# Mixture-of-experts stage: order of row loads, bias product and pair count around a group border

### Which function is being tuned?

```python
xn = _layernorm(x)                       # x: (32, 256, 128), 8192 tokens
return x + attention(xn) + ffn(xn)       # the change acts in ffn alone

def ffn(x):                              # 4 layers, 4 experts, top 2 of 4, H=128, F=512
    for l in range(4):
        x = _moe_layer(x, ...)
def _moe_layer(x, rw, rb, g, b, w1, b1, w2, b2):
    logits = einsum('bsh,he->bse', x, rw) + rb
    probs = softmax(logits); vals, idx = top_k(probs, 2); vals = vals / vals.sum(-1)
    xhat = (x - mean) * rsqrt(var + EPS)
    xe = xhat[None] * g + b
    h = gelu(einsum('ebsh,ehf->ebsf', xe, w1) + b1)
    y = einsum('ebsf,efh->ebsh', h, w2) + b2
    return sum over e of comb[b, s, e] * (x + y[e])
```

### Which lines change?

The group's reload and its first two row loads are issued in slot 17 of the phase before, rows first, instead of at slot 0 of the phase; in slots that prepare weights the bias product and its reader come after the router's product and its reader; the scalar engine's part of `prepare` comes ahead of the slot's gelus; the pair count, places, needs and plan each come one slot later.

```diff
     for s in range(NSLOTS + 4):
+        if (n := logits_at(s)) is not None:
+            reads["logits", n] = len(reads)
         if (w := prepare_at(s)) is not None:
             reads["offs", w] = len(reads)
-        if (n := logits_at(s)) is not None:
-            reads["logits", n] = len(reads)
-        if (q := route_at(s, 6)) is not None:
+        if (q := route_at(s, 7)) is not None:
             reads["counts", q] = len(reads)
...
             def load_stage(m):
                 g = m % 2
-                sp.wait_ge(scattered, 16 * GTILES * (m + 1))
                 sp.dma_start(stage[g][:], ...
...
-                if r == 0:
-                    sp.wait_ge(plan_ready, m + 1)
-                    load_stage(m)
-                    load_rows(n)
-                    load_rows(n + 1)
+                if s == 0 or r == 17 and m + 1 < NPHASES:
+                    first_of = 0 if s == 0 else (m + 1) * GROUPS_OF
+                    sp.wait_ge(plan_ready, phase(first_of) + 1)
+                    sp.wait_ge(scattered, 16 * GTILES * (phase(first_of) + 1))
+                    load_rows(first_of)
+                    load_rows(first_of + 1)
+                    load_stage(phase(first_of))
                 if k == 0 and phase(n + 2) == m:
                     load_rows(n + 2)
                 load_slot(s)
... scalar engine
+                    if (w := prepare_at(s)) is not None:
+                        prepare(w)
                     gelus(s)
...
-                    if (w := prepare_at(s)) is not None:
-                        prepare(w)
... vector engine
                     low(s)
-                    if (w := prepare_at(s)) is not None:
-                        prepare(w)
                 if (f := logits_at(s)) is not None:
                     take_logits(f)
                 if s < NSLOTS:
+                    if (w := prepare_at(s)) is not None:
+                        prepare(w)
...
-                    if (q := route_at(s, 6)) is not None:
+                    if (q := route_at(s, 7)) is not None:
                         route_places(q)
-                    if (q := route_at(s, 7)) is not None:
+                    if (q := route_at(s, 8)) is not None:
                         route_needs(q)
-                    if (q := route_at(s, 8)) is not None:
+                    if (q := route_at(s, 9)) is not None:
                         route_plan(q)
... tensor engine
                     up(s)
-                    if (w := prepare_at(s)) is not None:
-                        offsets(w)
...
                     route(f)
-                if s < NSLOTS and (q := route_at(s, 6)) is not None:
-                    count(q)
+                if s < NSLOTS:
+                    if (w := prepare_at(s)) is not None:
+                        offsets(w)
+                    if (q := route_at(s, 7)) is not None:
+                        count(q)
```

### What did one profiled run look like?

One profiled execution on the slowest core, in us unless ns is written; L12 is line 12 of the kernel. 1 busy time (PEld: TensorE's weight loads), 2 busy tenths in 40 slices (PEclk: granted clock), 3 DMA queues, 4 the chain that ended last, 5 costly groups with the idle time before them and its releaser, 6 DMA issues. The chain is left out here.

```text
span 4296.2 us, 85826 instructions
## 1 busy us (share of the span) xinstructions
PE 3827.4 (89%) x25410; PEld 2826.7 (66%) x25410; DVE 2750.4 (64%) x7247; ACT 2791.9 (65%) x6309; POOL 2094.2 (49%) x3037
## 2 busy tenths in 40 slices
PE   3479999999999999999999999298897987999977
PEld 2347777777777777777777777166676765766756
DVE  6646777777777777777777777364574654755521
ACT  3347777777777777777777777165564654656632
POOL 1106677776777776777767776420320302205220
PEclk8679999999999999999999999599998999999989
DMA  4370000000000000000000000455555456556546
GB/s 113 119 209 18 24 21 22 21 23 22 20 23 20 24 20 24 21 21 22 19 25 20 22 21 20 143 190 170 179 167 179 160 170 190 165 162 198 180 133 204
DMA packets 368349, 376.55 MB, mean 88 GB/s; under 512 B 37857, under 2 KB 326737, under 8 KB 368209
## 3 DMA queue, kind: packets, MB, share of 16 engines
q1 hardware_dynamic: 348352, 350.52, 26.9%
q0 software_dynamic: 10240, 22.04, 1.4%
q10 hardware_dynamic: 9616, 2.31, 0.3%
HBM read 286.37 MB, written 88.41 MB: 87 GB/s over the span
## 5 line engine op out<-in xcount | busy, mean ns | idle before, releaser
L1347 PE MATMUL psum<-at_qk 128*128 128x256 f32 (+1 forms) x2048 | 914.0, 528 | 6.4
L1085 DVE TENSOR_REDUCE at_nmax<-psum 128x2 f32<-128x256 f32 (+1 forms) x1024 | 562.6, 550 | 513.7 <-PE psum L1349 513.7
L1206 ACT ACTIVATE at_high<-psum 128x256 f16<-128x256 f32 (+1 forms) x1024 | 511.7, 500 | 370.5 <-PE psum L1364 370.5
L1197 ACT ACTIVATE at_prob<-psum,at_nmax 128x128 f32<-128x128 f32 (+1 forms) x2048 | 749.7, 426 | 2.8 <-DVE at_nmax L1085 2.7
L1093 DVE SCALAR_TENSOR_TENSOR at_low<-psum,at_high 128x256 f16<-128x256 f32 (+1 forms) x1024 | 567.2, 554 | 89.2 <-ACT at_high L1206 43.3
L1364 PEld LDWEIGHTS psum<-eye,at_prob 128*128 128x128 f32 x3072 | 367.7, 140 | 229.6 <-issue 126.9
L1364 PE MATMUL psum<-eye,at_prob 128*128 128x128 f32 x3072 | 502.7, 273 | 0.0
L1026 POOL TENSOR_TENSOR at_k_sin<-at_k_tok,sin 128x128 f32<-128x128 f32 x256 | 117.0, 457 | 759.7 <-ACT at_k_tok L1211 759.7
L1816 ACT ACTIVATE mo_yT<-psum,mo_wf 128x512 f32<-128x512 f32 x168 | 115.8, 689 | 441.2 <-PE psum L2186 441.2
L1756 POOL DMA_INDIRECT d_rows<-stage,mo_idx x256 | 260.1, 1016 | 250.3 <-DVE mo_idx L2031 166.6
L1380 PE MATMUL psum<-at_vals,at_high 128*128 128x99 bf16 x3072 | 370.0, 209 | 1.9 <-DVE at_low L1093 1.9
(11 more groups left out here) (288 smaller groups left out, 9714.9 us busy)
## 6 DMA issues: line engine op xcount, KB each, us to landing
mo_wr<-d_w SPq DMA_DIRECT2D x168, 768.0 KB, 4.2
mo_row<-d_rows SPq DMA_DIRECT2D x104, 272.0 KB, 4.7
mo_wf<-d_w SPq DMA_DIRECT2D x168, 132.0 KB, 4.2
stage<-d_rows SPq DMA_DIRECT2D x8, 2176.0 KB, 11.5
d_o<-at_o SPq DMA_DIRECT2D x128, 128.0 KB, 2.0
fi_o<-d_o SPq DMA_DIRECT2D x16, 1024.0 KB, 5.8
d_w<-mo_parts SPq DMA_DIRECT2D x16, 768.0 KB, 6.1
d_vs<-se_vals SPq DMA_DIRECT2D x8, 1056.0 KB, 6.4
```

The costliest lines, as they stand in the source:

```text
L1085: nc.vector.tensor_reduce(nmax[:, u, :], S[u % 2][:, 0:2 * unit_keys(u)].rearrange("p (a k) -> p a k", a=2), AX.X, ALU.max, negate=True).t ...
L1197: last = nc.scalar.activation(prob[:, u % 2, k * n:(k + 1) * n], S[u % 2][:, k * n:(k + 1) * n], ACT.Exp, bias=nmax[:, u, k:k + 1])
L1206: nc.scalar.activation(high[:, u % 2, 0:n], PT[u % 2][:, 0:n], ACT.Copy, scale=WEIGHT_SCALE).then_inc(high_ready, 1)
L1347: nc.tensor.matmul(out, qk[:, h, t * P:(t + 1) * P], qk[:, base:base + h + 2:h + 1, 0:n], start=True, stop=False)
```

### What were the times without the change?

| what | value |
|---|---|
| time, median of 3 | 4301.67 us (4297.40 to 4301.74) |
| profiled execution, own time | 4298.21 us |
| its span | 4296.2 us |
| PE busy | 3827.4 us (89%) |
| DVE busy | 2750.4 us (64%) |
| ACT busy | 2791.9 us (65%) |
| POOL busy | 2094.2 us (49%) |
| mean granted TensorE clock | 0.949 |

### Did it help?

Run time went down by 2.5%.

The changed kernel takes 4193.0 us (median of 4, 4192.11 to 4194.82) against 4301.7 us: ratio 0.9749, 95% interval 0.9732 to 0.9766, so 109 us faster. The profiled execution took 4194.82 us, its span is 4192.8 us (103.4 us less than before), the mean granted clock 0.958 (0.949 before), PE busy 3806.2 us (3827.4).

The account below looks back on a forecast made before the run. The prediction took the tensor engine to set the pace in the expert stage, with waits round the borders. Its terms, 71 + 10 + 14 + 10 = 105 us, gave 4197 us, rounded to 4200, range 4165 to 4250.

Parts of the forecast that it names:

- The border wait: At seven phase borders the tensor engine's wait for normalized rows at the transposition, 10.2 us each, should vanish: 71 us.
- The reason given for the wait: At a border, rows (4.7 us) and next weights (4.2 us) queue behind the group's reload, which takes 11.5 us.
- The clock: Round a border a multiplication costs 0.234 us against 0.214; about 2 us each time, 10 us in all saved.
- The count's wait: In the expert stage, counting a slot later should remove a wait of 2.0 us seven times: 14 us.
- The router's wait for the bias product: In the expert stage, 5.1 us six times; it mostly moves, with a third estimated saved, 10 us.
- The start gains little: At the expert stage's start little is gained, since the first weights still follow the reload; no size given.
- The way to end slower: Weights queue behind the reload: 15.7 us lost per border instead of 10.2, giving about 4315 us; chance of slower 0.04.

### Why the prediction came out right, and where its terms were not

The main cause is the early loads. With them alone the kernel took 4224.2 us instead of 4302.5 (78 us); the bias product alone gave 8 us, the later count alone 12 us, and the whole 109 us. The main wait of the kernel before, the transposition's wait for normalized rows at the seven borders between phases, was 73.0 us and is gone. The forecast was 4200 us in a range from 4165 to 4250, and 4193.0 us were measured. That the sum came so near (105 us forecast) is in part luck: the border gave 64 us in place of 71, the clock 21 in place of 10, and what the later count gave came from other waits than the one named.

*The border wait, forecast to vanish seven times for 71 us.* In the trace of before it was 73.0 us. It is gone at six borders; at the seventh the tensor engine waits 9.2 us for weights, so 64 us were gained in waiting. The forecast took it that the scatter, which sorts the rows into DRAM, would have ended when the loads ask for it. It had not at four borders: the sync engine waited 4.2, 4.4, 4.4 and 10.4 us for it. Three times the weights loaded ahead covered that, but for 0.7 us. At the last border they did not. That phase computes no router's logits for its own blocks, and the sync engine was through with the loads ahead of the wait 142 us after the reload before it, where it had been 147 to 148 us the other three times; the scatter let the rows go no sooner, 152 to 153 us after that reload each time.

*The reason given for the wait: the rows stand behind the 2176 KB reload in one queue.* This holds, but putting the rows first is the weaker of two cures. Rows ahead of the reload but still in slot 0 took 4246.2 us (56 us gained, 20.9 us of border waits left); both early but in the old order took 4219.9 us, the same within the intervals as early with rows first. So the lead does the work, and the new order adds nothing measurable to it. At the first border of the kernel before, the three row issues behind the reload took 7.72 us, and the first rows landed 10.0 us after the start of their issue:

```profile
2933.96 1.46 SPq L1695 DMA_DIRECT2D stage<-d_rows  x1
2937.07 7.72 SPq L1690 DMA_DIRECT2D mo_row<-d_rows  x3
```

With the rows ahead of the reload, still in slot 0, the two there landed in 4.0 and 4.5 us. That order decides when the issue is late fits what the Trainium skill says in "DMA: Bandwidth & Descriptors", section "Queues, rings and completion order", that each DMA engine takes a queue's descriptors in ring order; the traces agree in so far as the border waits are 73.0 us with the rows behind the reload and 20.9 us with the rows ahead of it.

*The clock, 10 us.* This term was mis-sized: the same products cost PE 21.2 us less busy time. I had counted only what follows the border gaps (and of some 2 us a border, which makes 14 us at seven, had put down 10). With the early loads alone the busy time fell by 9 us, close to the forecast; a further 14.5 us separate the whole change from the one without the later count. The later count alone did not lower it (3827.9 us against 3827.4), so the 14.5 us come from the parts together, and how they do is open. A wait of a few microseconds can cost more than its length. Here is the router's wait of the kernel before, on PE's timeline (start, length, and in brackets the idle time before it):

```profile
3267.13 1.84 PE L2209 MATMUL psum<-mo_rw,mo_freshT 128*128 128x4 f32 x8 [5.06 <-DVE mo_offs L1952]
3268.82 0.77 PE L2181 MATMUL psum<-mo_h_high,mo_wr 128*128 128x512 f32 x1
3269.40 0.63 PE L2182 MATMUL psum<-mo_h_low,mo_wr 128*128 128x512 f32 x1
...
3278.10 0.40 PE L2182 MATMUL psum<-mo_h_low,mo_wr 128*128 128x512 f32 x1
```

and the windows of the same kernel there (the clock is the third figure from the end):

```profile
3268.00:3272.00 4.00, 4.00 (x12) 3.28 (x13) 0.00 (x0) 0.00 (x0) 0.00 (x0) 0.50 0.00 0
3275.00:3279.00 4.00, 4.00 (x23) 3.40 (x22) 2.12 (x7) 4.00 (x9) 0.00 (x0) 1.00 0.63 207
```

Behind the gap of 5.06 us the clock is 0.50, that is 1.2 of 2.4 GHz, and the same product takes 0.63 us instead of 0.40. The Trainium skill, "TensorE: Matmul & The Clock Gate", section "What's actually happening", says that the engine is throttled by default and activity releases it, with 1.2 and 2.4 GHz as the two levels. The trace agrees in both levels.

*The count's wait, 14 us by its vanishing.* This step failed in its mechanism. The wait of 2.0 us vanished by name and came back as 1.8 us at the next block's transposition, seven times, with the later count alone as in the whole change. What sets it is the vector engine's routing chain, which the change leaves in slot 5. In the changed kernel, DVE and then PE:

```profile
2828.03 0.28 DVE L1981 TENSOR_REDUCE mo_lsum<-mo_lexp 128x32 f32<-128x128 f32 x1
...
2833.20 0.29 DVE L2018 TENSOR_TENSOR stage<-mo_kept,mo_kinv 128x128 f32<-128x128 f32 x1
...
2833.94 1.10 DVE L1880 TENSOR_SCALAR mo_xh<-mo_row 128x128 f32<-128x128 f32 x4
```

```profile
2831.46 1.88 PE L2187 MATMUL psum<-mo_h_whole,mo_wf 128*128 128x512 f32 x4
2835.10 0.66 PE L2157 MATMUL psum<-eye,mo_xh 128*128 128x128 f32 x4 [1.77 <-DVE mo_xh L1880]
```

The chain runs from 2828.03 to 2833.49 us and the next block's rows are normalized only behind it. What the later count did gain is another wait, 8.9 us at the transposition of fresh rows, and beside the rest of the change the 14.5 us of busy time. The size came out near the forecast by that, not by the reason given.

*The router's wait for the bias product, forecast to mostly move and to save a third of 30 us.* Right: six waits of 5.1 us became six of 3.0 us, 12 us in the trace and 8 us (4 to 12) when the bias product alone was moved.

*The start gains little.* Right: 31.7 us of waiting for rows became 25.5 us and 6.6 us for the first weights, which still follow the reload.

*The way to end slower: weights queued behind a reload that now falls into a running stretch.* It came true at one border of seven, where the scatter was late as well: 9.2 us.

### What carries over to other kernels?

A stall at a phase border that is fed by one queue can be cured by issuing a few slots sooner; reordering the queue helps only as far as the issue is late, and here was worth 56 of 78 us. Moving the consumer of a slow chain to a later slot moves its wait to the next thing that stands behind the same chain, so look for what else that engine owes before counting the wait as saved. Short waits of the tensor engine are worth more than their length when the granted clock falls behind them, so compare its busy time as well as its waits.

### What did the runs show of the hardware?

Behind short waits of the tensor engine the lower clock came at some and not at others. In the changed kernel a wait of 3.03 us was followed by it: a product that takes 0.40 us at the full clock took 0.63 us, and a window of 3 us there shows 0.50. With early loads in the old order a wait of 3.10 us was not, and the same kind of product took 0.40 us:

```profile
3229.75 1.08 PE L2229 MATMUL psum<-mo_gbT,mo_w_raw 128*128 128x1 f32 x8 [3.03 <-DVE logits L1936]
...
3231.27 0.63 PE L2183 MATMUL psum<-mo_h_low,mo_wr 128*128 128x512 f32 x1
```

```profile
3887.57 0.47 PE L2170 MATMUL psum<-mo_xhT_high,mo_wr 128*128 128x512 f32 x1 [3.10 <-issue]
3887.88 0.40 PE L2171 MATMUL psum<-mo_xhT_low,mo_wr 128*128 128x512 f32 x1
```

Nor does the number of waits tell it. With early loads and the bias product moved, two waits of about 2 us close together went with a mean clock of 0.95 to 0.97 over 50 us; in the kernel before, two of 1.98 and 2.30 us (window 3010 to 3060 us) went with 1.00, and a wait of 2.02 us was followed by 0.50 (2829 to 2832 us). The single waits of 1.7 to 1.9 us in the changed kernel went with 1.00 in all seven phases that have one.

An issue of weights on the sync engine's queue, 0.34 us elsewhere, took 5.27 to 6.44 us right behind the 2176 KB reload at all seven borders of the changed kernel. So a big transfer held up the issuing engine too, not only the transfers behind it.
